# A four-layer float32 block on eight cores: s5, graph attention, ssm and ff2 work spread anew over VectorE, ScalarE and GpSimd, with all orders new

### What does this kernel compute?

```python
# layer 0: state space layer (s5), then an MLP of 1024 (ff0)
mod = t @ Wm + bm                                   # shift, scale, gate, twice; cond = t @ Wc + bc
y_mod = _ln(y) * (1 + scale_a) + shift_a
_, xs = associative_scan(binop, (A, y_mod @ B_bar)) # complex decay, 64 states
y = y + gate_a * (2.0 * (xs @ Cc).real + D_diag * y_mod)
y_mod = (_ln(y) * (1 + scale_c) + shift_c) * (1 + scale_ff) + shift_ff
y = y + gate_ff * (gelu(y_mod @ W1 + b1) @ W2 + b2)
# layer 1: graph attention (gat), two directions d, 16 heads, 20 keys
self_feat = concat([v, q_exp]) @ W_self.T + b_self
kv = self_feat[:, :20]
aff = einsum(qh, kh) / sqrt(dh);  aff = where(mask, aff, NEG) + label_bias
w = softmax(aff);  out = einsum(einsum(w, kv), Wout[d]) + bout
x = v + relu(self_feat + out_0 + out_1)
# layer 2: two gated MLPs after layer norms, of 256 (ssm) and 512 (ff2)
x = x + gate_msa * (gelu(norm(x) @ ssm_w1 + ssm_b1) @ ssm_w2 + ssm_b2)
x = x + gate_mlp * (gelu_tanh(norm2(x) @ ff_w1 + ff_b1) @ ff_w2 + ff_b2)
# layer 3: attention of one head (att), then an MLP of 1024 (ff3), after rms norms
```

### What does the change do?

VectorE gives work away. In s5 the four row normalisations go to ScalarE (`s5_rows`, with a negative scaled mean from VectorE), the tables of the waves, the states of the second sequence and its residual to GpSimd. In gat the lower half of the features, the key blocks, the copies of the lower keys and the shift by the maximum go to GpSimd, the upper keys and the second query to ScalarE. In ssm and ff2 ScalarE makes the Gelu once, in full, into SBUF (`gt`), and VectorE rounds it by a copy (`hidden_round`) and subtracts from there. GpSimd makes the lower weights in halves. s5's gating and residual go tile by tile. The order of the loads and of all engines is new.

```diff
+        rounded = use("ssm", 0), use("ff3", 0)
+
+        def wait_g_hi(eng, u, n):
+
+            first, end = rounded
+            if first <= u < end:
+                eng.wait_ge(g_round_ready[u % HBANKS], 2 * ((u - first) // HBANKS) + n)
+            else:
+                eng.wait_ge(g_hi_ready, 2 * (u if u < first else u - end + first) + n)
...
             load(cols[:, :], A["cols"], L["small"])
+            load(wmod_a[:, :, :], A["wmod_a"], L["wmod_a"])
             load(X[:, 0:T, :], A["x"][0], L["x0"])
+            load_piece(0)
+            load(s5_b[:, :, :, :], A["s5_b"], L["s5_b"])
             load(X[:, T:NT, :], A["x"][1], L["x1"])
-            load(wmod_a[:, :, :], A["wmod_a"], L["wmod_a"])
-            load(s5_b[:, :, :, :], A["s5_b"], L["s5_b"])
-            load_piece(0)
             load(wmod_r[:, :, :], A["wmod_r"], L["wmod_r"])
+            load(s5_c[:, :, :], A["s5_c"], L["s5_c"])
+            load_adj(0)
+            load_piece(1)
             load_bias()
-            load(s5_c[:, :, :], A["s5_c"], L["s5_c"])
+            load_piece(4)
             load_piece(3)
-            load_piece(1)
+            load(w_gat_k[:, :, :], A["w_gat_k"], L["w_gat"])
             load_piece(2)
-            load_piece(4)
-            load(wmod_3[:, :, :], A["wmod_3"], L["wmod_3"])
-            load(wmod_2[:, :, :], A["wmod_2"], L["wmod_2"])
-            load(w_qpart[:, :, :], A["w_qpart"], L["w_qpart"])
-            load_adj(0)
-            load(w_gat_k[:, :, :], A["w_gat_k"], L["w_gat"])
             load_adj(1)
             load_piece(5)
+            load(wmod_2[:, :, :], A["wmod_2"], L["wmod_2"])
+            load(w_vproj[:, :, :], A["w_vproj"], L["w_att"])
+            load(wmod_3[:, :, :], A["wmod_3"], L["wmod_3"])
+            load_piece(7)
+            load(w_qpart[:, :, :], A["w_qpart"], L["w_qpart"])
             load_piece(6)
-            load_piece(7)
+            load_piece(8)
+            load_piece(9)
+            load_piece(11)
             load_piece(10)
-            load_piece(9)
-            load_piece(8)
-            load_piece(11)
-            load(w_vproj[:, :, :], A["w_vproj"], L["w_att"])
             load_piece(12)
...
-            def piece_lo(i, after=None):
+            def piece_lo(i, h, after=None):
 
                 pool.wait_ge(w_hi_ready, i + 1)
                 if after is not None:
                     pool.wait_ge(*after)
-                pool.tensor_tensor(piece(w_lo, i), w_ring[:, i % RING, 0:PIECES[i][2]], piece(w_hi, i),
+                half = slice(h * PIECES[i][2] // 2, (h + 1) * PIECES[i][2] // 2)
+                pool.tensor_tensor(piece(w_lo, i)[:, half], w_ring[:, i % RING, half], piece(w_hi, i)[:, half],
...
+            def s5_wave_part(i):
+
+                grid = [P, 2, STEP, STEP]
+                pool.wait_ge(trig_ready, 1)
+                pool.tensor_tensor(wave_part[:, i, :, :].rearrange("p i (c f) -> p i c f", f=STEP),
+                                   trig[:, 3:5, :].unsqueeze(3).broadcast_to(grid),
+                                   trig[:, 1 - i:3 - i, :].unsqueeze(2).broadcast_to(grid), ALU.mult)\
+                    .then_inc(wave_parts, 1)
+
+            def s5_wave_sum():
+                pool.wait_ge(wave_parts, 2)
+                pool.tensor_tensor(wave[:, :, :], wave_part[:, :, 0, :], wave_part[:, :, 1, :], ALU.add)\
+                    .then_inc(wave_tables, 1)
+
+            def gat_sf_lo(b):
+                pool.wait_ge(ga["sf_hi"], b + 1)
+                pool.tensor_tensor(h_lo[:, b, :, :], hT[:, b, :, :], h_hi[:, b, :, :], ALU.subtract)\
+                    .then_inc(ga["sf_lo"], 1)
+
+            def gat_kv_lo(b):
+                pool.wait_ge(ga["sf_lo"], b + 1)
+                pool.tensor_copy(kv_lo[b][:, :, :, :],
+                                 h_lo[:, b, :, 0:NONGT].unsqueeze(2).broadcast_to([P, K, HPC, NONGT]))\
+                    .then_inc(ga["kv_lo"], 1)
+
+            def gat_KB(b):
+                pool.wait_ge(ga["keys"], b + 1)
+                if b == 0:
+                    pool.wait_ge(consts_done, 4)
+                pool.tensor_tensor(KB[b][:, :, :, :], keys[:, b, :, :].unsqueeze(2).broadcast_to([P, 4, HPK, NONGT]),
+                                   head_mask[:, :, :].unsqueeze(1).broadcast_to([P, 4, HPK, NONGT]), ALU.mult)\
+                    .then_inc(ga["KB"], 1)
+
+            def gat_shift(b, t):
+                i = T * b + t
+                pool.wait_ge(ga["smax"], i + 1)
+                s = sco[b][t]
+                pool.tensor_tensor(s[:, :, :], s[:, :, :],
+                                   smax[:, i, :].unsqueeze(2).broadcast_to([P, 2 * HEADS, NONGT]), ALU.subtract)\
+                    .then_inc(ga["s_shifted"], 1)
+
+            def s5_states(b, t):
+                tok = slice(t * P, (t + 1) * P)
+                pool.wait_ge(s5["scan_ready"], b + 1)
+                pool.wait_ge(wave_tables, 1)
+                pool.wait_ge(s5["z_ready"], T * b)
+                pool.tensor_tensor(zz[b][:, :, tok], zst[b][:, tok].unsqueeze(1).broadcast_to([P, 2, P]),
+                                   wave[:, :, tok], ALU.mult).then_inc(s5["z_ready"], 1)
+
+            def s5_residual(i):
+                pool.wait_ge(upd_ready["s5"], i + 1)
+                pool.wait_ge(x_ready["s5"], T)
+                pool.tensor_tensor(X[:, i, :], X[:, i, :], upd[:, i, :], ALU.add).then_inc(x_ready["s5"], 1)
...
             constants()
+            s5_wave_part(0)
             inv_stds("s5", 0)
             inv_stds("s5", 1)
-            piece_lo(0)
+            s5_wave_part(1)
+            piece_lo(0, 0)
+            s5_wave_sum()
+            piece_lo(0, 1)
+            piece_lo(1, 0)
+            piece_lo(1, 1)
+            s5_states(1, 0)
+            s5_states(1, 1)
             inv_stds("ff0", 0)
-            piece_lo(1, after=(xn_ready, 5))
-            piece_lo(2)
-            piece_lo(3)
+            s5_residual(2)
+            piece_lo(2, 0)
+            s5_residual(3)
+            piece_lo(2, 1)
...
+            piece_lo(7, 0)
+            piece_lo(7, 1)
+            gat_sf_lo(0)
+            piece_lo(8, 0)
+            gat_KB(0)
+            piece_lo(8, 1)
+            piece_lo(9, 0, after=(x_ready["ff0"], 1))
+            gat_kv_lo(0)
+            piece_lo(9, 1, after=(s5["scan_ready"], 2))
+            gat_sf_lo(1)
+            gat_shift(0, 0)
+            gat_KB(1)
+            gat_kv_lo(1)
+            gat_shift(0, 1)
             gat_weigh(0, 0)
+            piece_lo(10, 0)
             gat_weigh(0, 1)
+            gat_shift(1, 0)
+            gat_shift(1, 1)
+            piece_lo(10, 1, after=(ga["keys"], 1))
             gat_weigh(1, 0)
             gat_weigh(1, 1)
...
+            def s5_rows(i):
+                act.wait_ge(neg_mean_ready, i // T + 1)
+                act.activation(xn[:, i, :], X[:, i, :], ACT.Identity, bias=neg_mean[:, i:i + 1], scale=rstd[:, i:i + 1])\
+                   .then_inc(xn_ready, 1)
...
                 u = use(n, b, j)
                 wait_hidden(act, u)
                 bank = PS[2 + u % HBANKS]
+                if n in ("ssm", "ff2"):
+                    act.wait_ge(ga["s_psum"], T if n == "ssm" else NT)
+                    if u >= rounded[0] + HBANKS:
+                        wait_g_lo(act, u - HBANKS)
                 for i in range(2):
-                    act.activation(bank[:, i * NTOK:(i + 1) * NTOK], bank[:, i * NTOK:(i + 1) * NTOK], MLPS[n][1],
+                    to = gt[:, u % HBANKS, i, :] if n in ("ssm", "ff2") else bank[:, i * NTOK:(i + 1) * NTOK]
+                    act.activation(to, bank[:, i * NTOK:(i + 1) * NTOK], MLPS[n][1],
                                    bias=col(f"{n}_b1", 2 * j + i)).then_inc(g_ready, 1)
...
+            def gat_kv_hi(b):
+                act.wait_ge(ga["sf_hi"], b + 1)
+                act.activation(kv_hi[b][:, :, :, :],
+                               h_hi[:, b, :, 0:NONGT].unsqueeze(2).broadcast_to([P, K, HPC, NONGT]), ACT.Copy)\
+                    .then_inc(ga["kv_hi"], 1)
+
+            def gat_q1(b):
+                act.wait_ge(ga["q_psum"], 2 * b + 2)
+                for k in range(K):
+                    act.activation(QT[b][:, 1, k, :], XT[b][:, k * NTOK:(k + 1) * NTOK], ACT.Identity,
+                                   bias=col("bq", K + k)).then_inc(ga["q1_ready"], 1)
...
+            cond_exp()
             s5_scalars()
             s5_magnitude()
             s5_trig()
             mod_rows("a")
-            cond_exp()
+            s5_rows(0)
+            s5_rows(1)
+            piece_hi(0)
             s5_modulate(0, 0)
+            s5_rows(2)
             s5_modulate(0, 1)
-            piece_hi(0)
-            bias_round()
+            s5_rows(3)
             s5_modulate(1, 0)
-            ident_round()
+            s5_diagonal()
             mod_rows("r")
             s5_modulate(1, 1)
-            s5_diagonal()
             s5_outputs()
+            piece_hi(1)
             gate_rows(0)
```

(270 more changed lines are left out.)

541 lines of the change are left out of this document (224 added, 317 removed).

### Where does the old version spend its time?

How to read it: one execution, slowest core, us unless ns; L and a number is a source line. 1 busy time by engine, 2 the same in 40 slices (tenths; PEclk the granted TensorE clock), 3 DMA queues, 4 the chain that set the end, 5 groups by cost and what they waited for, 6 DMA issues and landing times.

```text
span 167.5 us, 3300 instructions; the slowest of 8 cores (166.4 to 167.5 us)
## 1 busy us (share of the span) xinstructions
PE 153.6 (92%) x1165; PEld 136.4 (81%) x1169; DVE 118.3 (71%) x312; ACT 106.6 (64%) x226; POOL 52.9 (32%) x48
## 2 busy tenths in 40 slices
PE   6659999799999999998998999999799899999992
PEld 2226697578998999996997897999689788999992
DVE  1899478585856979799997558858776677733152
ACT  3444467676967946647284785896659539983840
POOL 8022500895460051963825571010110011600000
PEclk9995999999999999999999999999999999999999
DMA  3999999998008505428000000000000000000012
GB/s 94 281 318 296 320 298 301 311 293 241 16 0 196 184 0 156 131 94 244 7 4 0 0 4 0 0 2 4 0 2 0 0 4 0 0 4 0 0 37 92
DMA packets 4815, 16.48 MB, mean 98 GB/s; under 512 B 544, under 2 KB 1184, under 8 KB 4416
## 3 DMA queue, kind: packets, MB, share of 16 engines
q1 hardware_dynamic: 4800, 16.27, 31.9%
HBM read 15.74 MB, written 0.52 MB: 97 GB/s over the span
## 4 chain that ended last, share of the span: by engine, by line
PE 67%; DVE 24%; issue 3%; POOL 2%; DMA 2%; ACT 1%; DVEq 0%
PE bank L1064 19%; PE bank L1030 19%; PE bank L858 6%; PE bank L879 4%; PE bank L861 3%; PE bank L893 3%; PE bank L970 2%; PE bank L843 2%; DVE stats L1797 2%; DVE gat_sco L1989 2%; DVE gat_sco L2004 2%; DVE ssum L2011 2%; PE bank L1201 2%; DMA cols<-in_cols 2%; DVE smax L1998 1%
## 5 line engine op out<-in xcount | busy, mean ns | idle before, releaser
L473 POOL TENSOR_TENSOR w_lo_ff<-w_ring,w_hi_ff 128x1024 fp32r<-128x1024 f32 x10 | 24.2, 2434 | 15.5 <-ACT w_hi_ff L571 13.3
L480 POOL TENSOR_TENSOR rstd<-var_eps,half_neg 128x2 f32<-128x2 f32 x12 | 9.0, 752 | 55.3 <-DVE var_eps L1630 29.3
L625 ACT ACTIVATE g_hi<-bank,cols 128x256 fp32r<-128x256 f32 x44 | 18.4, 479 | 11.4 <-PE bank L1030 11.4
L1064 PE MATMUL bank<-w_hi_ff,g_hi 128*128 128x256 f32 x80 | 21.2, 292 | 0.0
L1064 PE MATMUL bank<-w_lo_ff,g_hi 128*128 128x256 f32 x80 | 20.4, 283 | 0.0
L1838 DVE TENSOR_TENSOR g_lo<-bank,g_hi 128x512 fp32r<-128x512 f32 x22 | 14.9, 687 | 4.6 <-ACT bank L633 4.5
L633 ACT ACTIVATE bank<-bank,cols 128x256 f32<-128x256 f32 x44 | 17.9, 461 | 0.0
L1064 PEld LDWEIGHTS bank<-w_hi_ff,g_hi 128*128 128x128 f32 x80 | 15.2, 189 | 0.4
L1030 PE MATMUL bank<-h_hi,w_hi_ff 128*128 128x256 f32 x80 | 14.5, 285 | 0.9 <-ACT h_hi L610 0.7
L1064 PEld LDWEIGHTS bank<-w_lo_ff,g_hi 128*128 128x128 f32 x80 | 15.2, 190 | 0.0
L1030 PE MATMUL bank<-h_hi,w_lo_ff 128*128 128x256 f32 x80 | 14.9, 281 | 0.0
(11 more groups left out here) (244 smaller groups left out, 399.9 us busy)
## 6 DMA issues: line engine op xcount, KB each, us to landing
w_ring<-in_piece SPq DMA_DIRECT2D x14, 512.0 KB, 6.1
wmod_r<-in_wmod_r SPq DMA_DIRECT2D x1, 1536.0 KB, 11.9
wmod<-in_wmod SPq DMA_DIRECT2D x1, 1536.0 KB, 12.9
wmod<-in_wmod SPq DMA_DIRECT2D x1, 1024.0 KB, 9.3
adj<-in_adj SPq DMA_DIRECT2D x2, 440.0 KB, 14.9
X<-in_x SPq DMA_DIRECT2D x2, 256.0 KB, 3.9
wmod_a<-in_wmod_a SPq DMA_DIRECT2D x1, 512.0 KB, 6.0
w_gat_k<-in_w_gat_k SPq DMA_DIRECT2D x1, 512.0 KB, 14.9
```

Of the source, the lines that this page charges most:

```text
L473: pool.tensor_tensor(piece(w_lo, i), w_ring[:, i % RING, 0:PIECES[i][2]], piece(w_hi, i), ALU.subtract).then_inc(w_lo_ready, 1)
L480: pool.tensor_tensor(rstd[:, own], var_eps[:, own], half_neg[:, :], ALU.pow).then_inc(rstd_ready, 1)
L625: act.activation(g_hi[b][:, 2 * j + i, :], bank[:, i * NTOK:(i + 1) * NTOK], MLPS[n][1], bias=col(f"{n}_b1", 2 * j + i)).then_inc(g_hi_rea ...
L1064: mm = pe.matmul(out_of(n, T * b + t), g[b][:, m, t * P:(t + 1) * P], w2(w, n, m), start=False, skip_group_check=True, stop=(last and m == ...
```

### What were the times without the change?

| | before |
| --- | --- |
| median of 3 runs | 168.78 us (168.73 to 168.89) |
| profiled execution | 169.4 us, span of the slowest core 167.5 us |
| PE busy | 153.6 us (92%) |
| VectorE (DVE) busy | 118.3 us (71%) |
| ScalarE (ACT) busy | 106.6 us (64%) |
| GpSimd (POOL) busy | 52.9 us (32%) |
| chain that ended last | PE 67%, DVE 24%, issue 3%, POOL 2%, DMA 2%, ACT 1% |

### Did it help?

Slower: a run takes 1.9% more time than it did.

| | before | changed |
| --- | --- | --- |
| median | 168.83 us (168.73 to 168.97) | 172.0 us (171.41 to 173.07) |
| ratio, 95% interval | | 1.0194 (1.0136 to 1.0252) |
| measured again, on the chip of the last two runs below | 169.09 us | 172.96 us, ratio 1.0189 (1.0132 to 1.0246) |
| profiled execution | 169.4 us, span 167.5 us | 173.07 us, span 171.3 us |

The changed kernel's cores differ: in the profiled execution they took 166.2 to 171.3 us, where those of before took 166.4 to 167.5. The page of the slowest core (core 3): busy times, TensorE's granted clock and GB/s in 40 slices of 4.3 us, and the chain that ended last (PE is TensorE, PEld its weight loads).

What follows compares the result with a forecast made beforehand. It took TensorE to bound ff0 and VectorE to bound s5 and the graph attention. 168.8 - 1.5 (graph attention) - 2.0 (s5), with zero for ssm and ff2, gave 165.3 us, range 162.8 to 168.4.

Steps and rivals of the forecast that it cites:

- ff0 is a full stream, so it moves ahead whole: Wide MLP ff0: TensorE never rests (20.00 of 20.00 us), so an earlier start, 2.0 us from s5, shifts all of it.
- counter-case: Graph attention: GpSimd's fixed order lags, weights come 2 to 3 us later, ff0 stalls on late weights; 170.5 us; slower 0.18.
- zero: ssm and ff2: one activation pass less against a rounding copy more, no change in time.
- 2.0 us on the path: s5: VectorE loses wave products (1.4 us) and four row normalisations (1.6 us); 2.0 us counted towards ff0's first matmul.
- 2.8 us freed: Graph attention: 4.6 us of shifts and key blocks off VectorE, less 1.8 us of latency for shifts on GpSimd.
- becomes the new limit: Graph attention: GpSimd, with eight operations of 1.28 us (10.2 us) and other work between in fixed order, limits the stage.
- 1.5 us counted: Graph attention: the gain entered in the sum, out of 2.8 us.

Runs made afterwards that it cites:

- the last two runs below: Changed kernel with two loads and the half of piece 13's lower weights moved: 168.19 us; changed kernel unedited, same chip: 172.96 us; before: 169.09 us.

### Why the prediction of a gain was wrong

The cause of the measured outcome is not the spread of work but two places in the new orders. The weights come in pieces through a ring of four buffers, and GpSimd makes a lower part of each (what rounding leaves). With the loads of two pieces moved behind loads that wait for nothing, and one half of another piece's lower part made later on GpSimd, the changed kernel took 168.19 us where the kernel before took 169.09 (ratio 0.9934, 0.9905 to 0.9964); unedited, on the same chip, 172.96 us (1.0189).

- **"ff0 is a full stream, so it moves ahead whole"**: this step, that ff0 starts earlier by what VectorE gives away ahead of it, failed most. In the new order of the loads two pieces that must wait for GpSimd's lower weights stand ahead of pieces that need not wait; the queue issued nothing from 7.4 to 19.8 us on the slowest core, the transfers fell to 258 and 153 GB/s from 16 to 24 us (342 and 340 with the loads and the half moved), and ff0 began at 31.0 to 33.4 us over the cores instead of 30.5 to 31.7 (31.0 to 32.4 with both moved). On the slowest core TensorE's clock fell to a mean of 0.71 behind the wait. The prediction named a stall on weights loaded later as part of its counter-case of 170.5 us, without a price of its own. The lateness differs from core to core, and the slowest core is the time.
- **In ssm and ff2, one activation pass less against a rounding copy more, "zero"**: failed by size and sign. ssm became 1.0 us shorter, ff2 2.0 us longer, and 3.2 on the cores whose clock fell. The sum weighed the passes and had no term for two engines in each other's way: GpSimd's half of a lower weight (1.29 us) ran while VectorE added a residual, which took 1.51 us instead of 0.42. With that half made later, ff2 took 15.0 us instead of 16.1 or 17.3, and no core's clock fell there. The residual has both inputs in SBUF, the on-chip memory, and ended 0.28 us after GpSimd's instruction. Over the eight cores the statistics (one input) took 0.41 us and the subtractions from PSUM, where matmuls put their results, 0.69, with a GpSimd instruction running and without. The Trainium skill, page "SBUF — State Buffer", section "Who interferes with whom", says that a VectorE instruction with two SBUF inputs contends with a GpSimd instruction that reads SBUF, and that the second one blocks until the first is done. The trace agrees. The 1.0 us by which ff2 at 15.0 us is still longer than before goes with TensorE idling 1.3 us in it instead of 0.3 to 0.4, mostly in one wait of 0.9 us for the lower half of its first input; it never waits there for the single Gelu or its copy. With VectorE's order put back as well this wait fell to 0.3 us, but one of 0.9 us for the next normalised rows took its place (15.3 us). Why ssm is shorter was not taken apart.
- **In s5 "2.0 us on the path"**: failed. VectorE's busy time from 16 to 20 us fell from 2.48 to 1.36 us (core 0), but the matmuls for the modulation began at 17.9 to 19.4 us over the eight cores, where they had begun at 17.6 to 18.7. TensorE was busy throughout (4.00 of 4.00 us); what VectorE gave away became idle time. The first normalised rows came later, at 12.9 to 13.4 us instead of 11.7 to 12.3: their variances, which stood ahead of the rotation products, now stand behind them, and the negative mean is one step more. The first tokens, too, landed at 6.8 to 7.9 us instead of 5.0 to 5.9, as the new order loads modulation weights ahead of them; what each of the two costs was not tried. A busy share of 85% from 21 to 31 us was taken for the path, while the products and rows counted in the sum had run at 12 to 16 us.
- **In the graph attention 2.8 us freed, GpSimd "becomes the new limit", 1.5 us counted**: the sign held, the size was 1.0 us, and the limit was another. From the last features to ssm's first matmul it took 23.3 us instead of 24.3. GpSimd's shifts took 1.27 us each as forecast, but it did not lag: the last weighting began 17.5 us after the last features, where it had been 19.1, and the counter-case's weights that come 2 to 3 us later did not appear. TensorE became the limit: it had idled 1.4 us in this stretch and idles 0.0 us after the change on all eight cores, where the chain of waits is its own matmuls alone. So with TensorE's list as it is no more than 1.4 us could be had, whatever VectorE gave away, and the prediction had no term for that.

### What carries over to other kernels?

In this kernel's load queue a load that waits for a buffer held up all behind it, so price a new load order by what stands behind each wait, and look at the transfer rate, not at the loads' number. Before taking work from an engine, look how long TensorE idles in that stage: 1.4 us bounded the gain in the graph attention, however much VectorE gave away. Before moving work to GpSimd, list what VectorE does at that time with two inputs in SBUF: 1.3 us of GpSimd can become 1.1 us of VectorE on the critical path. With several cores a stall of another length on each costs the longest one.

### What had not been expected of the hardware

All eight cores had the wait of 1.9 to 2.0 us in ff2, but TensorE's granted clock fell behind it on only four of them in one execution (17.3 us in ff2, the others 16.1), on two in another, and on three with the loads alone moved; with a wait of 0.9 us it fell on none. Such a fall cost 1.2 us, more than half of the wait that led to it. And very small VectorE steps are held as well: the negative mean of 128x2 elements, both inputs in SBUF, took 1.03 us instead of 0.16 while GpSimd made a lower weight.
